# Two bit searches with one operation a batch between them, and small values moved into the second search

### Which function is being tuned?

```python
def cond0(emb_s, emb_t, attention_weights, k):            # k = 2560
    adj = emb_s * emb_t * (softmax(attention_weights) / sqrt(n))
    adj = adj.at[:, diag, diag].set(-inf)
    _, idx = top_k(adj.reshape(g, n * n), k)
    return zeros.at[rows, idx].set(1.0).reshape(g, n, n)

def ffn0(x, w_gate, w_up, w_down):                        # mx = block quantisation by 32
    return mx_linear(silu(mx_linear(x, w_gate)) * mx_linear(x, w_up), w_down)

def cell(h, x):                                           # scanned over 256 steps
    gi, gh = x @ W_ih + b_ih, h @ W_hh + b_hh
    r, z = sigmoid(i_r + h_r), sigmoid(i_z + h_z)
    return (1 - z) * tanh(i_n + r * h_n) + z * h

x = x + ffn0(cond0(fside, cond, x, 2560), ...)
x = x + ffn1(gru(cond, x, ...), ...)                      # ternary weights, scaled by their mean |w|
```

### What was edited?

Three things are done.

The distance of a key was a difference times 65536 and then a sum, two VectorE operations a batch. Now ScalarE writes the upper keys times 65536 before the first search, the threshold is written times 65536, and one operation a batch subtracts and adds. Thresholds, distances, clamps and first compares go by pairs of batches; the same at the end of the second search.

The recurrence's small values (scales, biases, starting state) were formed on VectorE behind the mask. Now a function `prepare` forms them inside the second search, one group of operations a step, and ScalarE instead of VectorE scales the recurrent weights.

The up weights' transposes and copies stood between the searches, and now stand behind the second. All three weight sums on ScalarE stand behind the conversion of the recurrent weights; before, two stood ahead of the mask's copy. Their product on TensorE and the mean on VectorE come before the first tile's last products.

```diff
+        U_BANK = [0, 1, 3, 0]
...
@@ ScalarE
+            act.wait_ge(diag_ok, B)
+            for b in range(B):
+                nc.scalar.activation(kdist[:, b, :], khi[:, b, :], ACT.Copy, scale=65536.0).then_inc(kd_ok, 1)
             act.wait_ge(mxp_ok, 9)
...
                 if not s:
-                    for n in range(2):
-                        for c in range(4):
-                            weight_copy(n, c, c)
+                    for c in range(4):
+                        weight_copy(c + 1, 0, c, c)
+            act.wait_ge(gsc_ok, 2)
...
+            nc.scalar.activation(three_s[:, :, 0::2], three[:, :, 0::2], ACT.Copy, scale=gsc[:, 0:1]).then_inc(whs_ok, 1)
             for g in range(2):
                 part_copy(64 + g, g)
             for c in range(2):
-                weight_copy(2, c, 1 + 2 * c)
+                weight_copy(5 + c, 2, c, 1 + 2 * c)
+            for c in range(4):
+                weight_copy(7 + c, 1, c, U_BANK[c])
+            nc.scalar.activation(three_s[:, :, 1], three[:, :, 1], ACT.Copy, scale=gneg[:, :]).then_inc(whs_ok, 1)
...
-            weight_sum(0)
-            weight_sum(1)
             mask_copy(0, 0)
...
             nc.scalar.copy(whi[:, :, :], whs[:, :, :]).then_inc(whi_ok, 1)
-            weight_sum(2)
+            for n in range(3):
+                weight_sum(n)
@@ TensorE
                 if n == 1:
-                    pe.wait_ge(w0t_ok, c + 1)
+                    pe.wait_ge(w0t_ok, c + 4)
                 if n == 2:
-                    pe.wait_ge(w0t_ok, 8 + max(c - 1, 0))
+                    pe.wait_ge(w0t_ok, 4 if c < 2 else 10)
...
-                for n in range(2):
-                    for c in range(4):
-                        weight_transpose(n, c, c)
+                for c in range(4):
+                    weight_transpose(0, c, c)
             for g in range(2):
                 count(64 + g, g, gt_ok, 2 * g)
             for c in range(2):
                 weight_transpose(2, c, 1 + 2 * c)
+            for c in range(4):
+                weight_transpose(1, c, U_BANK[c])
...
             pe.wait_ge(left_ok, 1)
+            pe.wait_ge(w0t_ok, 10)
...
             accumulate_share(ps_z)
+            pe.wait_ge(wsum_ok, 3)
+            nc.tensor.matmul(pk[2][:, 16:19], meanf[:, :], wsum[:, :], start=True, stop=True).then_inc(wtot_ps, 1)
             pe_ffn0(13, 0, False)
...
+            pe.wait_ge(wmean_ok, 1)
+            accumulate_share(ps_n)
             for u in range(GI_FIRST, GI_FIRST + 12):
                 pe_gi(u, 0, 0)
-                if u == GI_FIRST + 3:
-                    pe.wait_ge(wsum_ok, 3)
-                    nc.tensor.matmul(pk[2][:, 16:19], meanf[:, :], wsum[:, :], start=True, stop=True).then_inc(wtot_ps, 1)
-                if u == GI_FIRST + 7:
-                    pe.wait_ge(wmean_ok, 1)
-                    accumulate_share(ps_n)
@@ VectorE (in search(s), each step p)
                     rebase(s, p - 1, 0)
+                    if s:
+                        prepare(p)
                     compare(s, p, 2)
...
+            def threshold(s, g):
+                two = slice(2 * g, 2 * g + 2)
+                dve.wait_ge(try_ok, 32 * s + 33 + g)
+                v.tensor_scalar(thr[s][:, two], try_at[s][:, two], -0.5, 1.0 if s else 65536.0, ALU.add, ALU.mult).then_inc(thr_ok, 1)
...
-                v.tensor_scalar(kdist[:, b, :], khi[:, b, :], thr[0][:, b:b + 1], 65536.0, ALU.subtract, ALU.mult).then_inc(kd_ok, 1)
-            for b in range(B):
-                dve.wait_ge(kd_ok, b + 1)
-                v.tensor_tensor(kdist2[:, b, :], kdist[:, b, :], klo[:, b, :], ALU.add).then_inc(kd2_ok, 1)
...
+            def distance(b):
+                dve.wait_ge(thr_ok, b // 2 + 1)
...
+                v.scalar_tensor_tensor(kdist2[:, b, :], kdist[:, b, :], thr[0][:, b:b + 1], klo[:, b, :],
+                                       ALU.subtract, ALU.add).then_inc(kd2_ok, 1)
...
+            search(0)
+            distance(0)
+            decide(0, 15, 1)
+            distance(1)
+            threshold(0, 1)
+            clamp(0)
+            clamp(1)
+            dve.wait_ge(kl_ok, 2)
+            compare(1, 0, 0)
+            compare(1, 0, 1)
+            distance(2)
+            distance(3)
+            clamp(2)
+            clamp(3)
...
+            compare(1, 0, 2)
+            compare(1, 0, 3)
+            search(1)
+            greater(0)
+            decide(1, 15, 1)
+            greater(1)
+            threshold(1, 1)
+            tie_keys(0, 0)
+            tie_keys(0, 1)
+            greater(2)
+            greater(3)
+            tie_keys(0, 2)
+            tie_keys(0, 3)
...
-            v.tensor_scalar(three_s[:, :, 0::2], three[:, :, 0::2], gsc[:, 0:1], None, ALU.mult).then_inc(whs_ok, 1)
-            v.tensor_scalar(three_s[:, :, 1], three[:, :, 1], gsc[:, 0:1], -0.5, ALU.mult, ALU.mult).then_inc(whs_ok, 1)
...
+            dve.wait_ge(wtot_ps, 1)
+            v.tensor_scalar(wmean[:, :], pk[2][:, 16:19], 1e-5, None, ALU.max).then_inc(wmean_ok, 1)
+            dve.wait_ge(wmean_ok, 1)
+            v.reciprocal(wsc[:, :], wmean[:, :]).then_inc(wsc_ok, 1)
             dve.wait_ge(x1_ps, 2)
```

More of the change, by code:

```diff
@@ L139, in adaln_ffn_d2 @@
         gsc = sb("gsc", [P, 2], F32)
+        gneg = sb("gneg", [P, 1], F32)
         gs = sb("gs", [P, 4], F32)
@@ L540, in part_copy, with weight_copy @@
                 nc.scalar.copy(cnt_sb[:, 2 * g:2 * g + 2], psA_bank[g][:, 0:2]).then_inc(part_sb, 1)
-            def weight_copy(n, c, bank):
-                act.wait_ge(w0t_ps, 4 * n + c + 1)
+            def weight_copy(k, n, c, bank):
+                act.wait_ge(w0t_ps, k)
                 nc.scalar.copy(wchunk_dst(w0T[n], n, c), pk[bank][:, 0:256].bitcast(BF16)
@@ L554, in _ @@
                 if not s:
-                    for n in range(2):
-                        for c in range(4):
-                            weight_copy(n, c, c)
+                    for c in range(4):
+                        weight_copy(c + 1, 0, c, c)
+            act.wait_ge(gsc_ok, 2)
+            three, three_s = (t[:, :, :].rearrange("p c (g m) -> p c g m", g=3) for t in (whh, whs))
+            nc.scalar.activation(three_s[:, :, 0::2], three[:, :, 0::2], ACT.Copy, scale=gsc[:, 0:1]).then_inc(whs_ok, 1)
             for g in range(2):
@@ L570, in mask_copy @@
                 nc.scalar.copy(mask_sb(j, c), mask_ps(j, c)).then_inc(selT_ok, 1)
-            weight_sum(0)
-            weight_sum(1)
             mask_copy(0, 0)
             for c in range(2, 4):
-                weight_copy(2, c, 1 + 2 * (c % 2))
+                weight_copy(9 + c, 2, c, 1 + 2 * (c % 2))
             inv_s, two_s = act.alloc_register("inv_s"), act.alloc_register("two_s")
@@ L1181, in _ @@
                 v.scalar_tensor_tensor(wn[n][:, :], wn[n][:, :], 1.5 * 2.0 ** 22 + 1.5, wm[n], ALU.min, ALU.subtract).then_inc(wr_ok, 1)
[L1183 to L1204, removed]
-                for b in range(B):
-                    compare(0, b)
-                decide(0, 0)
@@ new lines, in _, with compare, decide @@
+            keys = (khi, klamp)
+            def compare(s, p, b):
+                if b % 2 == 0:
+                    dve.wait_ge(try_ok, p * 2 + (32 * s + 1 + b // 2))
+                v.tensor_scalar(hit[:, b, :], keys[s][:, b, :], 2.0 ** (p - 16), try_at[s][:, b:b + 1],
+                                ALU.mult, ALU.is_ge).then_inc(hit_ok, 1)
+            def decide(s, p, g):
+                two = slice(2 * g, 2 * g + 2)
+                dve.wait_ge(base_ok, 30 * s + 2 * p + (g + 1 if p else 2))
+                dve.wait_ge(total_ps, p * 2 + (32 * s + g + 1))
+                v.scalar_tensor_tensor(try_at[s][:, two], psB_bank[g][:, 0:2], float(TOPK), base[s][:, two],
+                                       ALU.is_ge, ALU.add).then_inc(try_ok, 1)
@@ new lines, in rebase @@
+            def rebase(s, p, g):
+                two = slice(2 * g, 2 * g + 2)
+                dve.wait_ge(try_ok, p * 2 + (32 * s + g + 3))
+                v.tensor_scalar(base[s][:, two], try_at[s][:, two], 2.0, -0.5, ALU.mult, ALU.add).then_inc(base_ok, 1)
+            def threshold(s, g):
+                two = slice(2 * g, 2 * g + 2)
+                dve.wait_ge(try_ok, 32 * s + 33 + g)
+                v.tensor_scalar(thr[s][:, two], try_at[s][:, two], -0.5, 1.0 if s else 65536.0, ALU.add, ALU.mult).then_inc(thr_ok, 1)
@@ L1209, in search @@
+            def search(s):
+                decide(s, 0, 0)
                 for p in range(1, 16):
                     if p > 1:
[L1211 to L1230, removed]
-                v.tensor_scalar(kdist[:, b, :], khi[:, b, :], thr[0][:, b:b + 1], 65536.0, ALU.subtract, ALU.mult).then_inc(kd_ok, 1)
-            for b in range(B):
-                dve.wait_ge(kd_ok, b + 1)
-                v.tensor_tensor(kdist2[:, b, :], kdist[:, b, :], klo[:, b, :], ALU.add).then_inc(kd2_ok, 1)
@@ L1235, in _ @@
-            for b in range(B):
```

(103 more changed lines are left out.)

### What did one profiled run look like?

How to read it: one execution, slowest core, us unless ns; L and a number is a source line. 1 busy time by engine, 2 the same in 40 slices (tenths; PEclk the granted TensorE clock), 3 DMA queues, 4 the chain that set the end, 5 groups by cost and what they waited for, 6 DMA issues and landing times.

```text
span 571.9 us, 24045 instructions
## 1 busy us (share of the span) xinstructions
PE 457.0 (80%) x9749; PEld 370.9 (65%) x9749; DVE 438.9 (77%) x2325; ACT 300.2 (52%) x1325; POOL 88.3 (15%) x190
## 2 busy tenths in 40 slices
PE   4002766645879999999999999999999999978764
PEld 3001554435679877977887787788779778866642
DVE  6999998898887688668758856875886697567655
ACT  4198976672456455545544554454455445434524
POOL 1430000010030006003300600230051014001101
PEclk9999995565755555555555555555555555555555
DMA  8315000000000000000000000000000000000000
GB/s 301 141 47 174 3 2 2 1 1 1 3 3 3 3 3 5 2 13 3 4 3 13 3 4 11 4 3 3 12 4 3 13 3 5 2 13 2 3 12 9
DMA packets 8183, 12.03 MB, mean 21 GB/s; under 512 B 748, under 2 KB 6920, under 8 KB 8072
## 3 DMA queue, kind: packets, MB, share of 16 engines
q1 hardware_dynamic: 7920, 10.42, 5.4%
q10 hardware_dynamic: 152, 0.08, 0.0%
HBM read 9.45 MB, written 1.05 MB: 18 GB/s over the span
## 4 chain that ended last, share of the span: by engine, by line
PE 65%; DVE 20%; ACT 8%; issue 5%; DMA 1%; SPq 0%; POOL 0%; POOLq 0%; DVEq 0%; ACTq 0%
PE pk L988 36%; PE psA L890 8%; PE psA L829 7%; PE psA L757 4%; DVE pk L1477 3%; ACT rrow L654 3%; DVE hpart L1482 3%; ACT cnt_sb L540 2%; PE psB L761 2%; PE psB L864 2%; ACT zrow L656 1%; ACT wq L531 1%; PE psB L855 1%; PE psB L947 1%; DVE mxa L1144 1%
## 5 line engine op out<-in xcount | busy, mean ns | idle before, releaser
L988 PE MATMUL pk<-hpart,whi 128*128 128x4 f16 (+1 forms) x5120 | 227.1, 168 | 0.0
L988 PE MATMUL pk<-hpart,wlo 128*128 128x4 f16 x3072 | 187.6, 169 | 23.2 <-DVE hpart L1482 19.6
L988 PEld LDWEIGHTS pk<-hpart,wlo 128*128 128x128 f16 x3072 | 143.5, 105 | 86.7 <-DVE hpart L1482 84.7
L988 PEld LDWEIGHTS pk<-hpart,whi 128*128 128x128 f16 x5120 | 195.6, 103 | 0.0
L654 ACT ACTIVATE rrow<-pk 128x8 f32<-128x8 f32 x256 | 46.3, 181 | 132.0 <-PE pk L988 130.4
L1477 DVE TENSOR_TENSOR_SCAN pk<-rrow,pk 128x24 f32<-128x24 f32 x256 | 53.9, 211 | 72.2 <-ACT rrow L654 60.6
L656 ACT ACTIVATE zrow<-pk 128x16 f32<-128x16 f32 x256 | 49.3, 192 | 72.8 <-DVE pk L1477 72.8
L1482 DVE TENSOR_TENSOR_SCAN hpart<-zrow,pk 128x24 f16<-128x24 f32 x256 | 52.0, 203 | 27.5 <-ACT zrow L656 27.0
L890 PE MATMUL psA<-x1buf,wih 128*128 128x128 f32 x184 | 63.8, 456 | 0.5 <-DVE x1buf L1519 0.5
L757 PE MATMUL psA<-onesb,hit 128*128 128x1 bf16 x512 | 30.1, 169 | 41.0 <-DVE hit L1190 40.9
L660 ACT COPY pk<-gin 128x48 f32<-128x48 f32 x255 | 54.8, 215 | 0.0
(11 more groups left out here) (295 smaller groups left out, 754.7 us busy)
## 6 DMA issues: line engine op xcount, KB each, us to landing
w_g<-in_L_ffn_w_gate_dram SPq DMA_DIRECT2D x2, 1024.0 KB, 6.3
w_u<-in_L_ffn_w_up_dram SPq DMA_DIRECT2D x2, 1024.0 KB, 7.4
w_d<-in_L_ffn_w_down_dram SPq DMA_DIRECT2D x2, 1024.0 KB, 8.0
xs<-in_x_dram SPq DMA_DIRECT2D x4, 256.0 KB, 3.8
out_dram<-res SPq DMA_DIRECT2D x30, 32.0 KB, 1.6
whh<-in_L_cond_W_hh_dram SPq DMA_DIRECT2D x1, 768.0 KB, 10.2
wih<-in_L_cond_W_ih_dram SPq DMA_DIRECT2D x1, 768.0 KB, 10.9
lnw<-in_L_ffn_ln_weight_dram SPq DMA_DIRECT2D x1, 512.0 KB, 11.6
```

Of the source, the lines that this page charges most:

```text
L988: mm = nc.tensor.matmul(o, lhsT, rhs, start=False, stop=(last is not None and k == KC - 1), skip_group_check=True)
```

### How long did it take before?

| what | value |
|---|---|
| median of three runs | 573.69 us (573.69 to 574.01) |
| profiled execution, its own time | 573.6 us |
| its span in the profile | 571.9 us |
| TensorE / VectorE / ScalarE / GpSimd busy | 80% / 77% / 52% / 15% of the span |
| 52.4 to 79.5 us (first search): VectorE busy, granted clock | 24.30 of 27.10 us, 1.00 |
| 79.5 to 85.7 us (between the searches) | 5.77 of 6.20 us, 1.00 |
| 85.7 to 113.5 us (second search) | 24.62 of 27.80 us, 0.53 |
| 113.5 to 122.7 us (ties and mask) | 8.64 of 9.20 us, 0.50 |
| 144.2 to 572 us (recurrence): TensorE busy, granted clock | 393.15 of 427.8 us, 0.51 |

### What happened to the run time?

The edit hardly moved the run time (-0.37%).

The changed kernel took 572.51 us (median of 8 runs, 571.70 to 572.95) and the kernel before 574.33 us (8 runs, 573.10 to 575.93) on the same chips: a ratio of 0.9963, 95% interval 0.9952 to 0.9974, or 1.8 us faster. A later comparison on another chip gave 573.62 us (10 runs) against 574.02 us (19 runs), a ratio of 0.9996 (0.9983 to 1.0009). The gain is small, and on that chip it cannot be told from none. The profiled executions took 572.73 us with a span of 571.0 us, against 573.6 and 571.9 us.

A forecast was written before the change was run, and what follows sets the result against it. Where the change acts, VectorE was taken as nearly always busy, so most time there is its own. Terms −2.4 + 0.6 + 0.7 − 0.1 − 0.3 − 0.5 = −2.0 us gave 571.7 us, range 569.8 to 573.4.

The forecast's parts named there:

- Between the searches, −2.4 us: Between the searches: early scaled keys remove the differences, pairs taken apart hide the 0.50 us wait and a start wait; −2.4 us.
- Small operations in the steps, +0.6 us: Second search: with only 0.15 us of VectorE idleness a step, fifteen steps with small operations lose +0.6 us.
- GpSimd's initialisation, +0.7 us: Second search: GpSimd's initialisation moves there, waiting for the biases; if its memsets stall compares, +0.7 us.
- The mask, −0.3 us: After the second search: up transposes delay the prefix product, so the overlap there keeps only −0.3 us.
- Gates to quantised values, −0.1 us: Before the gates: 1.5 us of VectorE freed, but transposes wait for the weight sums' product; first quantised copy barely earlier, −0.1 us.
- Input products, −0.5 us: Input products: taking out the mean product (0.43 us for two matmuls) and an accumulate gives −0.5 us.
- The recurrence, 0: The recurrence, most of the span, was said to be untouched.
- The strongest way to slower: Second search: GpSimd's 2.7 us stalls compares almost fully, each step loses 0.2 us; ends near 574.9 us; slower given 0.06.

### Why was the prediction right or wrong?

The prediction was 571.7 us (569.8 to 573.4) and faster; the measured 572.51 us lies in the range. Its sum of terms, −2.0 us, does not come out in the stages: ahead of the recurrence they show a gain of 0.3 to 0.7 us. That the time came so near is in part luck. On another chip the changed kernel took 573.62 us and the kernel before 574.02, which is hardly a gain.

The main cause of the outcome: one operation a batch and the pairs taken apart won 2.3 us between the searches (8.31 to 6.02 us), and the second search then gave 2.5 us back (25.01 to 27.52 us) through what was moved into it. What is left comes from shorter input products (6.60 to 5.43 and 6.15 us). With only the distances and the pairs changed, the stretch from the first pair's last decision in the first search to the recurrence shrank by 2.1 us (64.71 to 62.59 us); with the whole change by 0.3 to 0.7 us. The profiles account for 0.6 to 0.9 us of the 1.8 us timed, recurrence included; single executions of one kernel differ by up to 3 us, so the rest stays open.

- **Between the searches, −2.4 us: right.** 8.31 to 6.02 us, and 6.01 to 6.20 in every run with that part. The three-operand operation took 0.75 us for 512 columns and the hidden waits paid for it.
- **Small operations in the steps, +0.6 us: the mechanism held, the size came out at 0.6 to 1.0 us.** With GpSimd's initialisation started only behind the mask, the second search took 25.97 us, and 25.37 us with the small values put back behind the mask. The second of these runs has one step of 2.03 us where all others took 1.68 us; against the 25.01 us of the kernel before, the small operations cost 0.96 us.
- **GpSimd's initialisation, +0.7 us: this term was mis-sized.** It costs 1.5 us: 27.52 against 25.97 us with its start alone moved behind the mask. The mechanism held: two pairs of compares were stretched, from 0.62 to 1.30 and 1.62 us, and every later step waits for the step before it. The Trainium skill, "SBUF — State Buffer", section "Who interferes with whom", says that a scalar operation of VectorE in a two-port mode and a GpSimd instruction exclude each other for the whole instruction, while a VectorE instruction with at most one SBUF input outside those modes does not contend. The traces fit this: up to 1.62 us for a pair of compares beside GpSimd, and 0.75 us for two products with one input in the accumulator banks, beside it and without it. In which mode a compare ran, no trace here shows.
- **One late decision in the second search: not predicted, 0.2 to 0.4 us where nothing was moved into it.** There the search took 25.20 us (only the distances and pairs changed) and 25.37 us (the small values put back), against 25.01 us before. The steps themselves kept their 1.68 us; a single one took 1.88 and 2.03 us, as VectorE idled 0.34 and 0.50 us ahead of one decision. The chain puts 0.40 us there down to issue, a wait for nothing that the profile shows; its cause stays open. In the changed kernel the step with the most excess before GpSimd starts, 1.95 us with one small operation in it, may hold some of the same delay; the chain has 0.11 us of issue there.
- **The mask, −0.3 us: missed.** It stayed at 9.86 us (10.07 in a second profile) against 9.88. The overlap is real: with the distances alone this stretch took 9.46 us. But the up weights' transposes stand ahead of the prefix product, VectorE idles 0.74 us for it where it idled 0.24 us before, and all was lost; with those transposes put back between the searches the stretch took 9.58 us. The step named this delay and put it too low.
- **Gates to quantised values, −0.1 us: the mechanism held.** From the second sigmoid's start to the first copy: 9.17 us before (125.46 to 134.63), 9.18 after (126.00 to 135.18). VectorE lost 1.6 us of work there, and the three weight sums took its place as what ends last. With the small values put back behind the mask the stretch from the mask's copy stayed at 12.66 us. The 0.3 us that the first profile lost lie ahead of the second sigmoid, which started 3.48 us behind the mask's copy and before 3.17 us; in the second profile it was 2.99 us, so this is no cost of the change.
- **Input products, −0.5 us: right in size, at like clocks.** 6.60 to 6.15 us in the changed kernel's second profile, and 5.43 in the first, where the granted clock was higher (0.73 against 0.50 from 138 to 141 us). The prediction named the wait for the sums' product, but not what it costs against leaving the product where it was: with the product, the mean and the accumulate back among the input products, the stretch from the mask's copy to the recurrence was 0.5 us shorter (20.37 against 20.88 us), as TensorE's transposes no longer waited for the sums.
- **The recurrence, 0: held.** 428.10 to 427.83 and 427.80 us, a difference within what the profiles of all kernels scatter (426.75 to 428.50).

The strongest way to slower was GpSimd stalling the compares for nearly its whole 2.7 us with 0.2 us lost in each step. It went 1.5 us and some 0.04 to 0.06 us a step (0.60 to 0.96 over 15 steps), not far enough to overrun the gains.

### What carries over to other kernels?

An operation moved into an "idle" place takes its followers along: ask which engine it releases, and what that engine then runs into. Here operations on one to eight columns cost 0.6 to 1.0 us and the GpSimd work that they released cost 1.5 us.

Before taking work off an engine, look for what ends second: with VectorE 1.6 us freer, three weight sums on ScalarE ended last, and a product put ahead of the transposes made them binding. Where whole times scatter by more than an effect, compare stage lengths between events of the same meaning.

### What did the runs show of the hardware?

The granted clock's course differs between executions of the same kernel: its mean over the span was 0.521 to 0.619 for the kernel before on one chip, with times of 573.99 to 576.02 us at any of them, and 0.52 to 0.62 for the changed one. In the changed kernel's first profile it was full until the mask, where the kernel before had fallen to half near 87 us:

```profile
85.70:111.00 25.30, 16.33 (x249) 11.84 (x249) 23.31 (x129) 16.15 (x83) 3.06 (x8) 1.00 0.01 2
114.00:121.00 7.00, 4.00 (x39) 3.08 (x39) 5.94 (x19) 4.48 (x10) 0.00 (x0) 1.00 0.00 1
122.50:126.00 3.50, 3.42 (x22) 2.33 (x20) 1.50 (x5) 2.16 (x4) 0.00 (x0) 0.51 0.00 0
138.00:142.50 4.50, 3.65 (x25) 3.46 (x26) 4.31 (x11) 2.36 (x6) 0.00 (x0) 0.82 0.00 0
```

These are stretches of the changed kernel: from and to, length, busy time of TensorE, its weight loads, VectorE, ScalarE and GpSimd with instruction counts, the granted clock, and two DMA columns. The clock of 1.00 in the search brought nothing: with the up weights put back the search took 27.33 us at a clock of 0.52, here 27.52 us. VectorE was busy for 23.31 of the 25.30 us.

Nor did the granted clock tell the length of the first gate products. TensorE's timeline in two kernels, first the one with GpSimd held back:

```profile
124.16 1.06 PE L841 MATMUL psB<-w0gT,selT 128*128 128x256 bf16 x4
125.02 1.06 PE L841 MATMUL psB<-w0uT,selT 128*128 128x256 bf16 x4
```

Its window around them:

```profile
121.00:126.00 5.00, 5.00 (x32) 3.85 (x31) 2.43 (x8) 2.90 (x6) 2.73 (x8) 1.00 0.00 0
```

Then the changed kernel's second profile:

```profile
124.55 0.99 PE L840 MATMUL psA<-w0uT,selT 128*128 128x256 bf16 x4
125.37 0.60 PE L840 MATMUL psB<-w0gT,selT 128*128 128x256 bf16 x4
```

Its window around them:

```profile
122.00:126.00 4.00, 4.00 (x30) 3.33 (x31) 1.42 (x6) 2.16 (x4) 0.00 (x0) 1.00 0.00 0
```

Both had a granted clock of 1.00 throughout, and the engine was busy without a gap ahead of them from 120.73 and from 121.97 us; four products took 1.06 us in one and, from 125.37 us on, 0.60 us in the other. What switches them is not shown here. In these two kernels the second sigmoid starts 3.49 and 2.99 us behind the mask's copy.
